# A gated Flamingo stack on one core: one combined norm in the setup, and one block up to the second attention's queries

**Trace summary.** The page is one execution under the profiler, slowest core; times in us unless marked ns, Lnnn a source line. Parts: engine busy times, 40 slices in busy tenths (PEclk is TensorE's granted clock), DMA queues, the critical chain, the costliest instruction groups (busy, mean ns, idle before and its releaser), DMA issues. The chain is left out here.

```text
span 1537.1 us, 24003 instructions
## 1 busy us (share of the span) xinstructions
PE 1433.8 (93%) x7405; PEld 1213.9 (79%) x7406; DVE 1101.4 (72%) x1735; ACT 840.1 (55%) x1956; POOL 351.9 (23%) x334
## 2 busy tenths in 40 slices
PE   4789999999999999999999998999996899799998
PEld 3668887878888888878888887888775899678877
DVE  7588888788788887887888247685563666677733
ACT  5377487475676676675674353464322777333221
POOL 4323333332333143153243110000001000043300
PEclk8899999999999999999999999999998899889999
DMA  5301210310311212112111003110006753054201
GB/s 175 136 28 47 90 59 22 110 40 20 116 34 53 83 55 68 55 48 89 34 48 55 22 28 128 42 42 14 1 1 114 155 98 56 4 165 126 66 14 41
DMA packets 68896, 99.20 MB, mean 65 GB/s; under 512 B 8391, under 2 KB 35688, under 8 KB 68712
## 3 DMA queue, kind: packets, MB, share of 16 engines
q1 hardware_dynamic: 61052, 83.21, 19.3%
q0 software_dynamic: 2240, 7.34, 1.7%
q10 hardware_dynamic: 5548, 7.94, 1.4%
HBM read 83.57 MB, written 14.89 MB: 64 GB/s over the span
## 5 line engine op out<-in xcount | busy, mean ns | idle before, releaser
L199 DVE SCALAR_TENSOR_TENSOR ncode<-nsign,ncode 128x512 f32<-128x512 bf16 (+1 forms) x462 | 363.8, 787 | 60.5 <-ACT nsign L731 28.2
L731 ACT ACTIVATE nsign<-nnorm 128x512 bf16<-128x512 f32 x420 | 247.6, 626 | 49.9 <-DVE ncode L199 45.3
L663 POOL CAST qk_hi<-raw_qk 128x512 fp32r<-128x512 f32 x62 | 45.5, 734 | 357.9 <-PE pj L936 355.1
L739 ACT ACTIVATE prob<-prob,nmax 128x128 f32<-128x128 f32 x256 | 99.2, 390 | 50.3 <-DVE nmax L851 50.3
L934 PE MATMUL pj<-v_hi,cT_hi 128*128 128x512 f32 x264 | 103.7, 393 | 3.3 <-ACT V L696 3.3
L934 PE MATMUL pj<-cT_hi,qk_hi 128*128 128x512 f32 x256 | 104.4, 408 | 0.3 <-ACT V L696 0.2
L935 PE MATMUL pj<-v_lo,cT_hi 128*128 128x512 f32 x264 | 102.8, 389 | 0.0
L934 PE MATMUL pj<-xT_hi,qk_hi 128*128 128x512 f32 x256 | 101.3, 396 | 1.3 <-ACT V L696 1.3
L936 PE MATMUL pj<-cT_hi,qk_lo 128*128 128x512 f32 x256 | 100.6, 393 | 0.0
L935 PE MATMUL pj<-cT_lo,qk_hi 128*128 128x512 f32 x256 | 100.5, 392 | 0.0
L935 PE MATMUL pj<-xT_lo,qk_hi 128*128 128x512 f32 x256 | 99.7, 389 | 0.0
(11 more groups left out here) (251 smaller groups left out, 3600.0 us busy)
## 6 DMA issues: line engine op xcount, KB each, us to landing
raw_qk<-in_wqk SPq DMA_DIRECT2D x31, 512.0 KB, 4.0
raw_o<-in_wo SPq DMA_DIRECT2D x32, 256.0 KB, 2.7
nraw<-in_nf_src POOLq DMA_DIRECT2D x28, 256.0 KB, 4.0
raw_v<-in_wv SPq DMA_DIRECT2D x28, 256.0 KB, 4.3
nf_dq<-nraw ACTq DMA_DIRECT2D x28, 256.0 KB, 2.7
qs<-q_rows SPq DMA_DIRECT2D x48, 128.0 KB, 5.5
raw<-nf_dq SPq DMA_DIRECT2D x22, 256.0 KB, 2.8
raw_first<-in_gq SPq DMA_DIRECT2D x18, 256.0 KB, 3.1
```

The lines of the kernel that those rows point to most:

```text
L199: return dve.scalar_tensor_tensor(code, sign, float(NF4_CODE[k + 1]), code, op0=ALU.min, op1=ALU.max)
L663: pool.tensor_copy(dst, src).then_inc(s_whi, 1)
L731: act.activation(nsign[:, k % 4, :], nnorm[:, c % 2, :], ACT.Sign, bias=-nf4_threshold(lev)).then_inc(s_nsign, 1)
L739: e = act.activation(prob[:, h % 2, tile(b)], prob[:, h % 2, tile(b)], ACT.Exp, bias=nmax[:, h % 2, b:b + 1], accum_out=rsum[:, h % 2, b:b ...
```

**Old kernel.**

| What | Value |
|---|---|
| median of three runs | 1537.84 us |
| the profiled execution's own time, its span | 1538.91 us, 1537.1 us |
| TensorE matmul busy | 1433.8 us (93%) |
| VectorE, ScalarE, GpSimd busy | 1101.4 (72%), 840.1 (55%), 351.9 (23%) us |
| last work of the setup ends, first matmul of attention 0 | 55.68, 56.83 us |
| last work of feed-forward 0's block ends, first work of attention 1 (semaphores cleared between) | 1157.96, 1160.09 us |
| query projections: first matmul starts, last one ends | 1161.5, 1185.3 us |
| first score matmul of attention 1 | 1188.43 us |
| granted clock of TensorE, 12 to 57 us | 0.77 |
| granted clock of TensorE, 1151 to 1162 and 1160 to 1186 us | 0.68 and 0.90 |
| granted clock of TensorE, 1130 to 1151 us | 1.00 |
| one store of a query piece on the sync queue, issue | 0.32 to 0.43 us |
| matmul starts apart, full clock and slowed | 0.23 and 0.43 us |

**Task.**

```python
# x, ctx: 8 x 128 x 512; g_xattn, g_ffn: two gains for each of two layers
x = layernorm(x)                      # (x - m) / sqrt(var + 1e-5)
# layer 0: cross attention, 32 heads of 128, with its own norm inside
h = x * rsqrt(mean(x * x) + 1e-5) * ln_weight
a = softmax(where(mask, (h Wq)(ctx Wk)' + bias, -inf)) (ctx Wv) Wout
x = x + tanh(g_xattn[0]) * (x + a)
x = x + tanh(g_ffn[0]) * ffn_nf4(layernorm(x))
# layer 1: cross attention, 32 query heads and 8 key heads of 16
q = layernorm(x) Wq;  k = ctx Wk;  v = ctx Wv
x = x + tanh(g_xattn[1]) * (softmax(q k' / 4) v Wo)
x = x + tanh(g_ffn[1]) * ffn_gptq(layernorm(x))
```

**Modification.** In the setup the mean square of the normalised row is computed as var * r * r from the row statistics, so the second root follows the first; one ScalarE pass applies both norms, VectorE multiplies by the norm weight, and a second ScalarE pass per tile, in the loop that evicts the transposed tiles, starts the residual in place (before: a gated copy on ScalarE and an addition on GpSimd). The setup's semaphores are cleared at its end. Attention 1's work moves into the block of attention 0 and feed-forward 0. The query weights are split during feed-forward 0's down projection; the first two query pieces run ahead of the last tile's transposes. The first two tiles' queries are copied from SBUF to SBUF in 48 copies of 16 rows by four heads by 128 columns, and the stores of the first half go to the queue behind them; later tiles still go by DRAM. GpSimd's clearing of the key tiles waits for the last down product.

```diff
+            nc.clear_and_free_semaphores(sems)
+            nc.all_engine_barrier()
+            sems.clear()
             flow = stack.enter_context(ExitStack())
             M.block = flow.enter_context(nc.Block())
             phase(attention0_phase, pbias, wqk0, wv0, wo0, nf4_src)
         M.w_raw = sb("w1_raw", [P, KT, D], F32)
-        M.s_wraw = [nc.alloc_semaphore(f"s_a1_wraw{k}") for k in range(KT)]
+        M.s_wraw = [sem(f"s_a1_wraw{k}") for k in range(KT)]
+        M.s_w_hi = sem("s_a1_w_hi")
...
-        flow.close()
-        nc.clear_and_free_semaphores(sems)
-        nc.all_engine_barrier()
...
+        flow.close()
...
-            for b in range(NB):
-                pool.wait_ge(s_gx, b + 1)
-                pool.tensor_tensor(M.acc[:, b, :], gated[:, b, :], M.acc[:, b, :], ALU.add).then_inc(s_acc, 1)
...
             ln_root.scalar(act)
-            context_high(0)
+            for b in range(3):
+                context_high(b)
+            rms_root.scalar(act)
             for b in range(NB):
-                act.wait_ge(s_x1, b + 1)
-                if b:
-                    act.wait_ge(s_ms, b)
-                act.activation(square[:, :], x1[:, b, :], ACT.Square,
-                               accum_out=mean_sq[:, b:b + 1]).then_inc(s_ms, 1)
-                if b + 1 < NB:
-                    context_high(b + 1)
-            rms_root.scalar(act)
-            act.wait_ge(s_tg, 1)
-            for b in range(NB):
-                act.activation(gated[:, b, :], x1[:, b, :], ACT.Copy, scale=M.tg[:, 0:1]).then_inc(s_gx, 1)
+                if b == 0:
+                    act.wait_ge(s_small, 5)
+                act.activation(xhat[:, b, :], M.acc[:, b, :], ACT.Identity, scale=r_both[:, b:b + 1],
+                               bias=shift_both[:, b:b + 1]).then_inc(s_xhat, 1)
+                if b + 3 < NB:
+                    context_high(b + 3)
...
+                if b == 0:
+                    act.wait_ge(s_ready, 1)
+                act.activation(M.acc[:, b, :], M.acc[:, b, :], ACT.Identity, scale=acc_scale[:, b:b + 1],
+                               bias=acc_shift[:, b:b + 1]).then_inc(s_acc, 1)
...
             ln_root.vector(dve)
-            for b in range(NB):
-                dve.tensor_scalar(x1[:, b, :], M.acc[:, b, :], M.mv[:, b, 0:1], M.rs[:, b:b + 1],
-                                  ALU.subtract, ALU.mult).then_inc(s_x1, 1)
+            dve.tensor_copy(r_ln[:, :], M.rs[:, :]).then_inc(s_small, 1)
+            dve.tensor_tensor(mean_r[:, :], M.mv[:, :, 0], M.rs[:, :], ALU.mult).then_inc(s_small, 1)
+            dve.tensor_tensor(M.nt[:, :], M.mv[:, :, 1], M.rs[:, :], ALU.mult).then_inc(s_small, 1)
+            dve.wait_ge(s_small, 3)
+            dve.tensor_tensor(M.nt[:, :], M.nt[:, :], M.rs[:, :], ALU.mult).then_inc(s_stats, 1)
+            dve.wait_ge(s_stats, 2 * NB + 1)
+            dve.tensor_scalar(M.ve[:, :], M.nt[:, :], EPS, None, ALU.add).then_inc(rms_root.asked, 1)
+            for b in range(3):
                 low(b)
-            dve.wait_ge(s_ms, NB)
-            dve.tensor_scalar(M.ve[:, :], mean_sq[:, :], 1.0 / D, EPS, ALU.mult, ALU.add).then_inc(rms_root.asked, 1)
             rms_root.vector(dve)
+            dve.tensor_tensor(r_both[:, :], r_ln[:, :], M.rs[:, :], ALU.mult).then_inc(s_small, 1)
+            dve.scalar_tensor_tensor(shift_both[:, :], mean_r[:, :], -1.0, M.rs[:, :], op0=ALU.mult,
+                                     op1=ALU.mult).then_inc(s_small, 1)
+            dve.wait_ge(s_tg, 1)
+            dve.tensor_scalar(acc_scale[:, :], r_ln[:, :], M.tg[:, 0:1], 1.0, ALU.mult, ALU.add)
+            dve.tensor_scalar(acc_shift[:, :], mean_r[:, :], M.tg[:, 0:1], -1.0, ALU.mult, ALU.mult).then_inc(s_ready, 1)
             dve.wait_ge(s_l, 16)
             for b in range(NB):
-                dve.scalar_tensor_tensor(xn[:, b, :], x1[:, b, :], M.rs[:, b:b + 1], lnw_b[:, :],
-                                         op0=ALU.mult, op1=ALU.mult).then_inc(s_xn, 1)
+                dve.wait_ge(s_xhat, b + 1)
+                dve.tensor_tensor(xn[:, b, :], xhat[:, b, :], lnw_b[:, :], ALU.mult).then_inc(s_xn, 1)
+                if b + 3 < NB:
+                    low(b + 3)
...
+            def load_first_queries(b):
+                for r in range(8):
+                    for part, src in enumerate((q_hi, q_hi, q_lo)):
+                        sp.dma_start(qs[rows16(r % 2, part), b, r // 2::4, :].bitcast(F32),
+                                     src[r * DH1:(r + 1) * DH1, :, tile(b)].bitcast(F32)).then_inc(s_in[b], 16)
+
             def store_queries(j):
                 for t in range(KT):
                     n = KT * j + t
@@ -1151,10 +1171,10 @@
             for b in range(2):
                 sp.wait_ge(s_zero, b + 1)
                 load_keys(b)
+            sp.wait_ge(s_qlo, KT)
+            for b in range(2):
+                load_first_queries(b)
             store_queries(0)
-            sp.wait_ge(s_qout[0], 16 * 2 * KT)
-            load_queries(0)
-            load_queries(1)
             for k in range(KT):
...
+                if b == 2:
+                    sp.wait_ge(s_qout[0], 16 * 2 * KT)
...
+            pool.wait_ge(M.down_done, NB)
...
-            for k in range(KT):
-                act.wait_ge(M.s_wraw[k], 16)
-                act.activation(w_hi[:, k, :], M.w_raw[:, k, :], ACT.Copy).then_inc(s_w_hi, 1)
             for n in range(2 * KT):
                 j, t = divmod(n, KT)
+                if n == 2:
...
+                if n == 2:
+                    before.transpose(pe, NB - 1)
+                if n % KT == 0:
+                    pe.wait_ge(before.s_lo, QUAD * (j + 1))
                 if n >= 4:
                     pe.wait_ge(s_qlo, n - 3)
+                else:
+                    pe.wait_ge(M.down_added, n + 5)
...
+                if b == 2:
+                    act.wait_ge(s_gu, 2 * len(PAIRS))
+                if 2 <= b < 2 + KT:
+                    act.wait_ge(M.s_wraw[b - 2], 16)
+                    act.activation(M.w1_hi[:, b - 2, :], M.w_raw[:, b - 2, :], ACT.Copy).then_inc(M.s_w_hi, 1)
...
+                if 2 <= b < 2 + KT:
+                    dve.wait_ge(M.s_w_hi, b - 1)
+                    dve.tensor_tensor(M.w1_lo[:, b - 2, :], M.w_raw[:, b - 2, :], M.w1_hi[:, b - 2, :],
+                                      ALU.subtract).then_inc(M.s_w_lo, 1)
...
                     weight_transposes(t + 1)
-            for b in range(NB + 1):
-                if b == NB:
-                    ln.transpose(pe, b - 1)
-                    break
+            for b in range(NB):
```

More of the change, by code:

```diff
@@ L126, in flamingo @@
         M.w_raw = sb("w1_raw", [P, KT, D], F32)
-        M.s_wraw = [nc.alloc_semaphore(f"s_a1_wraw{k}") for k in range(KT)]
-        phase(ffn0_phase, wq1, nf4_src)
-        flow.close()
-        nc.clear_and_free_semaphores(sems)
-        nc.all_engine_barrier()
[L133 to L137, removed]
+        M.s_wraw = [sem(f"s_a1_wraw{k}") for k in range(KT)]
+        M.s_w_hi = sem("s_a1_w_hi")
+        M.s_w_lo = sem("s_a1_w_lo")
+        with ExitStack() as above_wT:
+            M.raw_first = sb("raw1_first", [P, 3, D], I32, above_wT)
+            M.scale_first = sb("scale_first", [P, 3, D], F16, above_wT)
+            M.zeros_first = sb("zeros_first", [P, 3, D], U8, above_wT)
+            M.shift = sb("shift", [P, 1], I32, above_wT)
+            sb("skip_shift", [P, 120], F32, above_wT)
+            M.w1_hi = sb("w1_hi", [P, KT, D], F32R, above_wT)
+            sb("up_to_codes", [P, 32512], F32, above_wT)
+            M.w1_lo = sb("w1_lo", [P, KT, D], F32R, above_wT)
+        phase(ffn0_phase, wq1, nf4_src)
+        sb("home_of_first", [P, 3 * D + 3 * D // 2 + 3 * D // 4 + 128], F32)
         M.s_first_in = [sem(f"s_f1_in0{u}") for u in range(3)]
@@ L218, in setup_phase @@
     s_stats = sem("s_ln0_stats")
-    s_ms = sem("s_mean_square")
-    s_x1 = sem("s_x1")
+    s_small = sem("s_norm_scalars")
+    s_xhat = sem("s_xhat")
+    s_ready = sem("s_acc_scalars")
     s_acc = sem("s_acc_start")
-    s_gx = sem("s_gated_x1")
     s_xn = sem("s_xn")
@@ L245, in setup_phase @@
         c_nat = sb("c_nat", [P, NB, D], F32, local)
-        x1 = sb("x1", [P, NB, D], F32, local)
+        xhat = sb("xhat", [P, NB, D], F32, local)
         xn = sb("xn", [P, NB, D], F32, local)
-        square = sb("square", [P, D], F32, local)
-        gated = sb("gated", [P, NB, D], F32, local)
         lnw_b = sb("lnw_b", [P, D], F32, local)
@@ L258, in setup_phase @@
         v1T = sb("v1T", [P, TOK], F32, local)
-        mean_sq = sb("mean_sq", [P, NB], F32, local)
+        r_ln, r_both, shift_both, mean_r, acc_scale, acc_shift = (
+            sb(n, [P, NB], F32, local) for n in ("r_ln", "r_both", "shift_both", "mean_r", "acc_scale", "acc_shift"))
         g_sb = sb("g_sb", [P, 4], F32, local)
@@ L1069, in attention1_phase @@
     LAG_T, LAG_V = 3, 4
-    s_w_hi = sem("s_a1_w_hi")
-    s_w_lo = sem("s_a1_w_lo")
```

(30 more changed lines are left out.)

**Effect.** Change in run time: +0.49%.

The changed kernel takes 1546.96 us (median of 4 executions, 1545.68 to 1549.47), the kernel before beside it 1537.13 us: ratio 1.0049, 95% interval 1.0027 to 1.0071: 9.8 us more by the medians, 4 to 11 by the interval. The profiled executions span 1547.7 and 1537.1 us.

The account below looks back on a forecast made before the run. TensorE was taken to set the pace, so only its waits count; 4 us less in the setup and about 0 to 1 less in second attention gave 1533 us, 8 times in 10 between 1525 and 1540.

Parts of the forecast that it names:

- The merged block: Second attention: query projections start at 1151 instead of 1161.5 us and end near 1174 instead of 1185.
- the 10 us named: Second attention: scores of the first tile could start 10 us earlier, nearly all going back into ScalarE's wait.
- The wait for the output weights: ScalarE's third step in second attention: weights arrive within 5 us of before, so nearly all the 10 us gain is lost.
- the price of a copy: Sync queue, second attention: 48 copies and eight stores at 0.45 us each, as key loads, last until about 1189 us.
- The sum: Whole kernel: 4 us less from the setup and about 0 to 1 us less from second attention, giving 1533 us.
- its other side: Second attention: at 0.59 us a copy, output weights some 12 us later, kernel near 1546 us; chance of slower 0.07.
- The setup: Start of the kernel: 5 us less from the value product, about 1 us more from clearing semaphores, net 4 us less.
- the clearing of semaphores: End of the setup: the added clearing costs about 1 us.
- The value product: Setup: it starts near 42 instead of 47 us, 5 us less.
- the key product: Setup: it starts 2 us later, near 27.5 us, as the tiles' multiplications alternate with the last context splits.
- the three passes of a tile: Setup, transposed half: ScalarE carries three passes per tile, about 1.5 us.

**Why the prediction was wrong.**

**The main cause.** The change copies the first two tiles' queries from SBUF to SBUF in 48 small copies on the sync queue. Each holds the queue for 0.596 us, 0.65 with the gap to the next, and all of them from 1163.75 to 1195.1 us. The output weights stand behind them and behind eight stores, and are issued 14.9 us later than before (1200.25 against 1185.37). ScalarE, whose order of steps is fixed, needs them in its third step and waits 20.37 us, until 1205.3 us where the kernel before went on at 1195.2. These 10.1 us are the kernel's loss: 9.8 us by the medians, 10.6 between the two profiled spans, with 342 us from there to the end in both. With the 48 copies replaced by the old stores and 12 loads, and all the rest of the change kept, the kernel took 1521.62 us, 25 us less; with the same bytes in 96 copies it took 1577.87 us, 30.9 us more, so it is the number of the copies that costs and not their bytes.

**The merged block: right.** The forecast was that the query projections would start at 1151 and end near 1174 instead of 1161.5 and 1185; they run from 1150.71 to 1173.3, at a granted clock of 1.00 (1151 to 1162 us) where the stretch was at 0.68 before. This looks worth more than the 10 us named: with the 12 loads in place of the copies the kernel came 16.0 us below the one before, ratio 0.9914 (0.9884 to 0.9945). There ScalarE's third step starts at 1177.6 us, 17.5 us earlier: 13.4 from the earlier end of the projections (1171.85 us; 1.6 of them had been gained before the projections began), 4.1 because ScalarE goes on 5.7 us after the weights' first issue instead of 9.8.

**The wait for the output weights: right mechanism, wrong size.** The prediction said that the copies would push the output weights back and that the gain would go into ScalarE's wait for them, but put their arrival within 5 us of where it was. The step that failed is the price of a copy, taken from the key loads as 0.45 us with the gap to the next. At that price 48 copies hold the queue for 21.6 us; they held it for 31.35, 0.65 us each. The eight stores behind them took 5.15 us instead of 3.6 (0.32 to 0.43 us is what a store of the first half took in the kernel before; its second half's took up to 1.15). So the output weights were issued at 1200.25 us and not at 1189. They then let ScalarE go on after 5.0 us instead of 9.8, which was not forecast and gave 4.8 us back; why was not tried. The sum also had a gap of its own: at its own price the weights were issued 3.6 us later than before, yet it booked 0 to 1 us less.

The price had been taken from loads from DRAM, where the change copies between SBUF tiles, and no such copy stood in the trace of before. As its other side the prediction named 0.59 us a copy, with the weights 12 us late and 1546 us. That is the mechanism that came, but the number is in part luck: 1546 counts 12 us of lateness less 4 us from the setup, where 10.1 us came and nothing from the setup.

The Trainium skill says ("DMA: Bandwidth & Descriptors", section "Issuing engines are not separate DMA queues") that the sequencer's time to initiate a DMA "is usually small relative to the DMA itself". One copy here, 0.60 us to issue and 2.0 us from there to landing, does not contradict that sentence, which is about one DMA. For the run of 48 the issue time is what counts, for in this trace landings overlap and issues on one queue do not: 31 us of issuing, where a copy has landed 2.0 us (median) after its issue.

**The setup: 4 us forecast, nothing measured.** The new setup alone, in the kernel before, left the time where it was, ratio 0.9999 (0.9984 to 1.0015). The sum was 5 us for an earlier value product less 1 for the clearing of semaphores. The clearing was right: from the setup's last work to the next matmul it is 2.1 us (53.78 to 55.88) where it was 1.2. The value product is the mis-sized term: it started at 44.4 us in the profile of the change and at 43.2 in that of the new setup alone, not at 42, so 2.6 to 3.7 us earlier and not 5. In the profile of the change the key product started at 28.3 and not 27.5, and its slowed part (matmuls 0.43 us apart) lasted until about 34 us, where before it ended at 28.3; it ended at 36.9 us, where before it ended at 32.7. What slowed it stays open: the granted clock on record for 29 to 34 us is 1.00 there, the level of 2.4 GHz, and 0.59 in the profile with the 12 loads, which shows the same pace until 33 us. And ScalarE's scaling passes took 0.81 us, where the copies that the estimate used took 0.6, so the three passes of a tile came to 1.70 us instead of 1.5. What is left after the clearing is some 1 to 3 us at the start of attention 0, which the measured times cannot tell from nothing.

**Where a gain shows only in part.** With the output weights moved ahead of the copies ScalarE no longer waited, but the kernel still took 1542.1 us: in the profile of its slowest execution the third tile's loads, behind the same copies, held TensorE for 10.18 us. Taking one load out of a queue's jam can pass the wait to the next.

**What to carry to other kernels.**

Count the issues of a queue in the stretch where the kernel depends on it, and look at what stands behind them: a shortcut that replaces 12 large loads by 48 small copies can cost more than the round trip that it saves, even where each copy lands sooner after its issue. Price an issue from a transfer of the same kind, or take the dearest near row. And where several ideas come in one change, run them apart: here the block with its early projections was worth 16 us, the new setup nothing that could be measured, and the copies cost 25.

**What the runs showed of the hardware.**

A copy from SBUF to SBUF took the sync queue a median of 0.59 to 0.60 us to issue whether it held 32 KB (48 copies) or 16 KB (96 copies), 16 rows each, while a load of 128 KB from DRAM into the same tile had a median of 0.45 us; the 12 loads that took the place of the copies, in one run, took 0.56 us each with the gap (6.74 us in all). Landing went the other way round: 2.0 us (median) from issue to landing for the copies, 5.2 us for the loads. Why the issue of such a copy is the dearer one was not tried.
